# Non-local block on one Trainium2 core: the next image's phi split over ten ticks, and two of ScalarE's DMAs issued by the sync engine

## The chip, the cores and the metric

The kernel runs on one core of one Trainium2 chip. The metric is the device time of one execution in microseconds (us). The engines are TensorE (PE), VectorE (DVE), ScalarE (ACT), GpSimd (POOL) and the sync engine (SP), which here only issues DMAs. A row "SPq" or "ACTq" is a DMA issue in the instruction stream of that engine.

## The reference

The input x is 8 images of 256 channels x 2304 pixels (48 x 48), float32. Cut to what matters:

```
theta = conv1x1(x, w1, b1)        # 128 channels, reshaped to (2304, 128)
phi   = conv1x1(x, w2, b2)        # reshaped to (128, 2304)
g     = conv1x1(x, w3, b3)        # reshaped to (2304, 128)
att   = softmax(theta @ phi, axis=-1)      # 2304 x 2304 per image
y     = (att @ g).reshape(128, 48, 48)
out   = x + conv1x1(y, w4, b4)
```

## The kernel before

**Precision.** Most products are made of three matmuls: each float32 operand is split into a rounded part ("hi", type fp32r) and the rest ("lo"), and hi x hi, lo x hi and hi x lo are added in PSUM (`three`, L435 to L437). So every operand needs a rounding copy and a subtraction somewhere: phi_hi is a cast on VectorE (L760), phi_lo a subtraction on GpSimd (`rest_of_phi`, L396); pt_hi is a copy on ScalarE (L706, L710), pt_lo a subtraction on VectorE (L793, for the block turned by TensorE) and on GpSimd (L414, for the two blocks turned another way).

**Steps and ticks.** An image has 18 blocks of 128 rows of the score matrix. A step takes 3 of them, so an image has 6 steps (s = 0 to 5), and 8 images have 48. A step is written as 18 ticks (t), and each engine runs its own list of work in the order of the ticks; engines wait for each other by semaphores alone. In a step, TensorE makes the scores of the *next* step's three blocks against phi (18 units of 384 columns, two per tick up to tick 5, one per tick up to tick 11), turns one of this step's blocks of probabilities (L557, every second tick), and multiplies the turned probabilities with g (`weigh`, into ps_y) four ticks behind (`LAG`). `weigh` of a pair of ticks waits for pt_lo of that pair from both VectorE (`lo_ready`) and GpSimd (`lo0_ready`). From tick 12 on, steps 0 to 4 also project a chunk of the next image (theta, phi, g; step 2 two chunks); step 5 and the whole last image do not.

**The split of phi.** phi of the next image may replace the rounded phi only when the scores of step s = 4 have read it. Unit 12 + c, at tick 6 + c, is the last one to read chunk c. So step 4 (`SPLIT_STEP`) holds all six splits, at the ticks of `PHI_AT`: on VectorE the cast stands at the end of its tick, and on GpSimd the subtraction stands after that tick's pt_lo (pt_lo comes at odd ticks) and after `rest_of_theta` (th_lo, L387, at tick 12, which waits for VectorE's th_hi, L746). Step 5 then scores against the new phi from its tick 0 (`wait_phi`), and VectorE begins step 5's scores only after GpSimd's last pt_lo of step 4 (`dve.wait_ge(lo0_ready, ...)` at tick 0).

**The two blocks that DMAs turn.** VectorE transposes 32 x 32 squares inside each span (L800, ticks 4 to 9, six spans), and 24 DMAs per step put squares in their places: SP issues 8 for the first block (L279) and 8 for both blocks together (L288); ScalarE issues the 8 remaining squares of the second block (`move_square`, L660), two at tick 11 and one at each of ticks 12 to 17. SP's L288 and ScalarE's first one wait for the sixth transposed span. All 24 count on `block_moved`. ScalarE waits for the full count before its copy at tick 1 of the next step (L710), and then come L706, L710, an exponential, and at tick 4 the copy of y out of PSUM (`copy_y`, L640), which TensorE's first `weigh` of the step (key 0, tick 4) waits for, as it does for GpSimd's pt_lo. Behind the moves, SP's queue holds the load of the residual input, the store of the g chunk, loads of g and of x. Step 5 has the load of the first part of g between L279 and L288.

The exponentials of the next step's third block stand at ScalarE's ticks 12 to 14, and the first of them waits for VectorE's row maximum of tick 11 (L777).

## Time and profile before

| | |
|---|---|
| time, median of 3 runs | 1340.39 us (1339.84 to 1340.87) |
| the profiled execution: its time | 1343.5 us |
| its span, first to last instruction | 1341.7 us |
| granted TensorE clock, mean | 0.995 |
| busy: PE / DVE / ACT / POOL | 95% / 77% / 66% / 60% |
| DMA | 209.79 MB in 134678 packets |

The page gives busy time by engine and by line. The queries used below also give the instructions of one engine in order of time ("timeline": start, duration, line, and in brackets the idle time before it with the releaser), who waited for whom in total, DMA share by stretch, and the chain of work that ended last. A matmul's recorded end overlaps the start of the next.

### The profile page before, as it was taken

The numbers are of one execution on the slowest core, as the hardware profiler recorded it, in microseconds if no ns is written. First come the engines' busy times: TensorE is split into PE (matmuls) and PEld (weight loads), VectorE is DVE, ScalarE is ACT, GpSimd is POOL, SyncE is SP. The second block draws the span as 40 slices with busy tenths as digits, with TensorE's granted clock in tenths as the row PEclk, the third lists the DMA queues.
The fourth block names the chain that finished last, engine by engine and source line by source line (L and its number), as shares of the span: only waits on it lengthen the run. The fifth ranks groups of instructions, "written<-read, shape, count | busy, mean of one in ns | idle before, by whom it ended". The sixth has DMA issues, their size and how long they took to land.

```text
span 1341.7 us, 23234 instructions
## 1 busy us (share of the span) xinstructions
PE 1272.0 (95%) x7632; PEld 1232.3 (92%) x7632; DVE 1032.0 (77%) x2266; ACT 892.1 (66%) x2024; POOL 799.0 (60%) x616
## 2 busy tenths in 40 slices
PE   7699999999999998999989999999999999999996
PEld 7699989999889998999989999899988999888995
DVE  6777788778877788787877877788777877887783
ACT  4566666767666676677666766676657676676674
POOL 2267565666656766567656667466575675744444
PEclk9899999999999999999999999999999999999999
DMA  5656547664486445855557556566656566366444
GB/s 158 156 143 186 154 107 206 165 183 119 119 222 189 131 131 134 242 142 137 157 136 220 140 152 174 146 172 165 157 159 177 141 183 172 107 176 149 123 112 113
DMA packets 134678, 209.79 MB, mean 156 GB/s; under 512 B 22944, under 2 KB 79264, under 8 KB 134560
## 3 DMA queue, kind: packets, MB, share of 16 engines
q1 hardware_dynamic: 102368, 160.76, 45.3%
q10 hardware_dynamic: 32192, 47.54, 12.4%
q8 instruction: 64, 1.05, 0.3%
q14 instruction: 54, 0.44, 0.1%
HBM read 57.21 MB, written 37.75 MB: 71 GB/s over the span
## 4 chain that ended last, share of the span: by engine, by line
PE 61%; DVE 17%; POOL 8%; DMA 4%; SPq 4%; ACT 3%; issue 3%; ACTq 1%
PE ps_s L435 10%; PE ps_s L437 9%; PE ps_s L436 9%; DVE quads L800 8%; PE ps_y L435 8%; PE ps_y L437 7%; PE ps_y L436 7%; DVE prob L771 6%; PE ps_t L557 4%; POOL pt_lo L414 4%; POOL phi_lo L396 3%; PE ps_s L443 3%; DMA prob<-quads 3%; SPq L288 2%; DVE pt_lo L793 2%
## 5 line engine op out<-in xcount | busy, mean ns | idle before, releaser
L414 POOL TENSOR_TENSOR pt_lo<-prob,pt_hi 128x512 fp32r<-128x512 f32 x432 | 555.8, 1293 | 417.9 <-ACT pt_hi L710 417.5
L771 DVE TENSOR_SCALAR_CACHE_REDUCE prob<-ps_s 128x768 f32<-128x768 f32 x432 | 407.9, 947 | 131.0 <-POOL pt_lo L414 69.3
L634 ACT ACTIVATE prob<-prob,neg_max 128x768 f32<-128x768 f32 x432 | 401.8, 930 | 16.6 <-DVE neg_max L777 14.3
L435 PE MATMUL ps_y<-pt_hi,g 128*128 128x384 f32 x864 | 333.4, 386 | 37.3 <-POOL pt_lo L414 27.9
L706 ACT ACTIVATE pt_hi<-ps_t 128x256 fp32r<-128x256 f32 x432 | 164.7, 381 | 286.6 <-PE ps_t L557 160.8
L710 ACT ACTIVATE pt_hi<-prob 128x512 fp32r<-128x512 f32 x432 | 272.0, 630 | 99.2 <-DMA prob<-quads 99.1
L435 PE MATMUL ps_s<-phi_hi,th_hi 128*128 128x384 f32 x864 | 298.9, 346 | 10.7 <-DVE prob L771 9.3
L437 PE MATMUL ps_y<-pt_hi,g 128*128 128x384 f32 x864 | 295.3, 342 | 0.0
L436 PE MATMUL ps_y<-pt_lo,g 128*128 128x384 f32 x864 | 294.7, 341 | 0.0
L436 PE MATMUL ps_s<-phi_lo,th_hi 128*128 128x384 f32 x864 | 292.1, 338 | 0.0
L437 PE MATMUL ps_s<-phi_hi,th_lo 128*128 128x384 f32 x864 | 291.4, 337 | 0.0
L800 DVE STREAM_TRANSPOSE quads<-prob 128x768 f32<-128x768 f32 x288 | 268.7, 958 | 0.7 <-ACT prob L634 0.4
L793 DVE TENSOR_TENSOR pt_lo<-ps_t,pt_hi 128x256 fp32r<-128x256 f32 x432 | 179.8, 418 | 94.3 <-ACT pt_hi L706 94.2
L435 PEld LDWEIGHTS ps_y<-pt_hi,g 128*128 128x128 f32 x864 | 162.8, 188 | 47.1 <-issue 29.5
L435 PEld LDWEIGHTS ps_s<-phi_hi,th_hi 128*128 128x128 f32 x864 | 163.0, 189 | 15.5 <-issue 8.0
L557 PE MATMUL ps_t<-ident,prob 128*128 128x128 f32 x864 | 164.9, 272 | 10.0 <-DVE pt_lo L793 7.1
L436 PEld LDWEIGHTS ps_y<-pt_lo,g 128*128 128x128 f32 x864 | 164.3, 190 | 0.0
L436 PEld LDWEIGHTS ps_s<-phi_lo,th_hi 128*128 128x128 f32 x864 | 163.1, 189 | 0.0
L437 PEld LDWEIGHTS ps_y<-pt_hi,g 128*128 128x128 f32 x864 | 162.7, 188 | 0.0
L437 PEld LDWEIGHTS ps_s<-phi_hi,th_lo 128*128 128x128 f32 x864 | 162.5, 188 | 0.0
L557 PEld LDWEIGHTS ps_t<-ident,prob 128*128 128x128 f32 x864 | 120.3, 141 | 28.6 <-DVE pt_lo L793 11.0
L387 POOL TENSOR_TENSOR th_lo<-th_sum,th_hi 128x384 fp32r<-128x384 f32 x48 | 49.6, 1033 | 93.9 <-DVE th_hi L746 93.9
(90 smaller groups left out, 1345.4 us busy)
## 6 DMA issues: line engine op xcount, KB each, us to landing
prob<-quads SPq DMA_DIRECT2D x384, 144.0 KB, 3.8
prob<-quads SPq DMA_DIRECT2D x384, 72.0 KB, 2.0
prob<-quads ACTq DMA_DIRECT2D x384, 72.0 KB, 3.7
xc<-x SPq DMA_DIRECT2D x48, 384.0 KB, 5.3
g_rows<-g_stage SPq DMA_DIRECT2D x48, 384.0 KB, 4.4
g<-g_rows SPq DMA_DIRECT2D x48, 384.0 KB, 7.0
res<-x SPq DMA_DIRECT2D x48, 384.0 KB, 5.0
out<-res ACTq DMA_DIRECT2D x47, 384.0 KB, 3.3
```

The costliest lines, as they stand in the source:

```text
L387: nc.gpsimd.tensor_tensor(lo, th_sum[:, :], hi.bitcast(F32), ALU.subtract).then_inc(theta_ready, 1)
L414: nc.gpsimd.tensor_tensor(ring_moved(pt_lo, k), moved_pair(s, k), ring_moved(pt_hi, k).bitcast(F32), ALU.subtract).then_inc(lo0_ready, 1)
L435: nc.tensor.matmul(dst, w_pair[0], x_pair[0], start=begin, stop=False)
L436: nc.tensor.matmul(dst, w_pair[0], x_pair[1], start=False, stop=False)
L437: return nc.tensor.matmul(dst, w_pair[1], x_pair[0], start=False, stop=end)
L557: last_mm = nc.tensor.transpose(ps_t[:, (PAIRS * g_step + k) % TURNED, j * MID:(j + 1) * MID], prob[:, s % 2, MOVED, (t + j) * MID:(t + j ...
L634: nc.scalar.activation(prob[:, s % 2, q, cols], prob[:, s % 2, q, cols], ACT.Exp, bias=neg_max[:, s % 2, q:q + 1], accum_out=part_sum[:, s ...
L706: nc.scalar.activation(ring_turned(pt_hi, k), turned_pair(g_step, k), ACT.Copy).then_inc(hi_ready, 1)
L710: nc.scalar.activation(ring_moved(pt_hi, k), moved_pair(s, k), ACT.Copy).then_inc(hi0_ready, 1)
L771: nc.vector.tensor_scalar(prob[:, s % 2, q, part * 2 * UNIT:(part + 1) * 2 * UNIT].rearrange("p (u c) -> p u c", u=2), ps_s[:, at:at + 2, ...
L793: nc.vector.tensor_tensor(ring_turned(pt_lo, k), turned_pair(steps_before, k), ring_turned(pt_hi, k).bitcast(F32), ALU.subtract).then_inc( ...
L800: nc.vector.transpose(quads[:, q, :, k * SPAN:(k + 1) * SPAN, :].rearrange("p b t a -> p t b a"), prob[:, s % 2, q, k * PART:(k + 1) * PAR ...
```

## The change

The six splits of phi in step 4 move from ticks 10, 10, 11, 13, 14, 16 to ticks 8, 10, 12, 14, 16, 17, on VectorE and on GpSimd alike, since both read `PHI_AT`. The two squares that ScalarE issued at tick 11 (`LATE`) are issued by SP instead, right behind its eight L288 issues; ScalarE keeps six, from tick 12. Each is a DMA of 72 KB as before.

```diff
-    PHI_AT = {10: (0, 1), 11: (2,), 13: (3,), 14: (4,), 16: (5,)}
+    PHI_AT = {8: (0,), 10: (1,), 12: (2,), 14: (3,), 16: (4,), 17: (5,)}
...
-    MOVE_AT = {max(TURN_AT) + 2: [(0, 0), (0, 1)]} | {max(TURN_AT) + 3 + i: [divmod(i + 2, QUADS)] for i in range(6)}
-    assert sum(MOVE_AT.values(), []) == [(r, b) for r in range(ALONE) for b in range(QUADS)] and max(MOVE_AT) < BLOCKS
+    LATE = [(0, 0), (0, 1)]
+    MOVE_AT = {max(TURN_AT) + 3 + i: [divmod(i + 2, QUADS)] for i in range(6)}
+    assert sum(MOVE_AT.values(), LATE) == [(r, b) for r in range(ALONE) for b in range(QUADS)] and max(MOVE_AT) < BLOCKS
...
+                for r, b in LATE:
+                    sp.dma_start(prob[b * QUAD:(b + 1) * QUAD, s % 2, MOVED - 1, r * BLOCKS * QUAD:(r + 1) * BLOCKS * QUAD],
+                                 quads[r * QUAD:(r + 1) * QUAD, MOVED - 1, b, :, :].rearrange("p t a -> p (t a)")
+                                 ).then_inc(block_moved, 16)
```

The last lines stand at the end of `move_both`, which SP runs once per step.

## Rows read from the trace of the kernel before

**Rows 1.** Page part 1: busy time, share of the span, instructions.

```profile
PE 1272.0 (95%) x7632; PEld 1232.3 (92%) x7632; DVE 1032.0 (77%) x2266; ACT 892.1 (66%) x2024; POOL 799.0 (60%) x616
```

**Rows 2.** What TensorE waited for: us in total, times, longest.

```profile
PE ps_y L435 <- POOL pt_lo L414: 27.9, 36, 3.4
PE ps_s L435 <- DVE prob L771: 9.3, 11, 1.6
...
PE ps_y L435 <- ACT y_t L640: 3.8, 6, 1.2
```

**Rows 3.** Timeline of TensorE, step 4 of the fourth image into step 5.

```profile
664.81 0.43 PE L435 MATMUL ps_y<-pt_hi,g 128*128 128x384 f32 x1
...
665.43 1.50 PE L443 MATMUL ps_s<-w,xc 128*128 128x128 f32 x12
...
669.85 0.42 PE L435 MATMUL ps_y<-pt_hi,g 128*128 128x384 f32 x1 [0.59 <-POOL pt_lo L414]
...
673.38 0.42 PE L435 MATMUL ps_y<-pt_hi,g 128*128 128x384 f32 x1 [0.95 <-POOL pt_lo L414]
...
676.68 0.42 PE L435 MATMUL ps_y<-pt_hi,g 128*128 128x384 f32 x1 [0.17 <-POOL pt_lo L414]
...
679.89 0.41 PE L435 MATMUL ps_s<-phi_hi,th_hi 128*128 128x384 f32 x1 [0.84 <-DVE prob L771]
```

**Rows 4.** Timeline of GpSimd, the same step.

```profile
660.29 1.29 POOL L414 TENSOR_TENSOR pt_lo<-prob,pt_hi 128x512 fp32r<-128x512 f32 x1
662.78 1.29 POOL L414 TENSOR_TENSOR pt_lo<-prob,pt_hi 128x512 fp32r<-128x512 f32 x1 [1.20 <-ACT pt_hi L710]
666.31 2.03 POOL L396 TENSOR_TENSOR phi_lo<-phi,phi_hi 128x384 fp32r<-128x384 f32 x2 [2.23 <-DVE phi_hi L760]
668.29 1.41 POOL L414 TENSOR_TENSOR pt_lo<-prob,pt_hi 128x512 fp32r<-128x512 f32 x1
...
670.75 1.14 POOL L387 TENSOR_TENSOR th_lo<-th_sum,th_hi 128x384 fp32r<-128x384 f32 x1
...
677.46 1.28 POOL L414 TENSOR_TENSOR pt_lo<-prob,pt_hi 128x512 fp32r<-128x512 f32 x1
```

**Rows 5.** Timeline of VectorE, the same step.

```profile
661.31 1.83 DVE L800 STREAM_TRANSPOSE quads<-prob 128x768 f32<-128x768 f32 x2
...
665.88 0.62 DVE L760 CAST phi_hi<-phi 128x384 fp32r<-128x384 f32 x2
...
668.48 0.55 DVE L741 TENSOR_TENSOR th_sum<-ps_s,b_row 128x384 f32<-128x384 f32 x1
669.06 0.86 DVE L746 CAST th_hi<-th_sum 128x384 fp32r<-128x384 f32 x1
```

**Rows 6.** All casts of phi (L760): duration ns min/median/max, first and last start.

```profile
L760 DVE CAST phi_hi<-phi x48: 340/536/844, 11.2 to 1160.4; 128x384 fp32r<-128x384 f32 x48
```

**Rows 7.** What ScalarE waited for: us in total, times, longest.

```profile
ACT pt_hi L706 <- issue: 119.9, 47, 3.9
ACT pt_hi L710 <- DMA prob<-quads: 99.1, 41, 5.4
ACT prob L634 <- DVE neg_max L777: 14.3, 34, 3.3
```

**Rows 8.** Timeline of SP, step 5 of the fourth image.

```profile
695.56 5.98 SPq L288 DMA_DIRECT2D prob<-quads  x8
```

**Rows 9.** Timeline of ScalarE, the same step: its two issues of tick 11.

```profile
694.72 1.21 ACTq L660 DMA_DIRECT2D prob<-quads  x2
```

**Rows 10.** Windows of that step: us, busy us by engine (instructions), clock, DMA share, GB/s.

```profile
694.00:696.00 2.00, 2.00 (x13) 1.70 (x11) 2.00 (x5) 0.02 (x1) 1.11 (x1) 1.00 0.49 120
696.00:698.00 2.00, 1.40 (x9) 1.12 (x8) 1.65 (x6) 1.83 (x5) 0.00 (x0) 1.00 0.84 228
...
700.00:702.00 2.00, 2.00 (x13) 2.00 (x13) 0.95 (x2) 1.50 (x5) 1.21 (x1) 1.00 1.05 220
```

**Rows 11.** Chain of work that ended last, end of the same step.

```profile
700.88 6.39 DMA prob<-quads
```

## The prediction

> **What bounds the kernel now.** I read the page's busy times first: TensorE is busy for 1272.0 of 1341.7 us [rows 1]. So no edit can win more than the 69.7 us in which it idles, part of which is the start and the end of the program. The second view is the list of what TensorE waited for: the largest entry is GpSimd's pt_lo, 27.9 us in 36 waits, and next VectorE's scores copy, 9.3 us in 11 [rows 2]. The third view tells where: the timeline of TensorE in a step 4, where phi is split. There it goes without a gap until `weigh` of key 8 (664.81), and then stops four times: 0.59, 0.95, 0.17 us for pt_lo, and 0.84 us for the first scores copy of step 5 [rows 3]. That is 2.55 us. Seven of the eight images have such a step (the last has no next image), so this place holds 7 x 2.55 = 17.9 us at most, 1.3% of the time.
>
> The fourth view is GpSimd in the same step [rows 4]. It idles 2.23 us until 666.31, waiting for the first cast of phi, and from there runs without idle to 677.46 + 1.28 = 678.74: six phi_lo of about 1.02 us (2.03 for two), th_lo, and the pt_lo between. All four of TensorE's stops come from that stretch, the last one through VectorE, which starts step 5 only behind the last pt_lo. So GpSimd has a late burst with idle time in front of it.
>
> The other border of a step is set by DMAs. ScalarE waits for the moved squares in 41 steps, 99.1 us [rows 7], but TensorE feels it in few: six times through the copy of y that stands behind that wait (3.8 us), and the longest wait for pt_lo, 3.4 us [rows 2], which is the last step's, where no next scores fill the time. In step 5 of the fourth image the last square is issued by SP at 700.88 and lands 6.39 us later [rows 11].
>
> **The split of phi, step by step.** The work is the same: six casts, six phi_lo. Only its order moves.
>
> Chunk 0 goes to tick 8. VectorE ends the transposition of tick 8 at 661.31 + 1.83 = 663.14 [rows 5]; a cast takes 0.34 us at its shortest [rows 6], and GpSimd stands idle then (its pt_lo of tick 7 ends at 661.58 [rows 4]). So phi_hi is there at 663.5 and phi_lo ends at 664.5. The pt_lo of tick 9, which ran from 662.78, is now queued behind it: 664.5 to 665.8. TensorE's `weigh` of key 8 waits for that pt_lo; with the 0.15 us that lie between a pt_lo's end and its matmul (669.70 to 669.85 [rows 3, 4]) it starts at 665.95 and not at 664.81. **This is a new stall of 1.14 us**, and the theta projection behind it (665.43, 1.50 us [rows 3]) ends at 668.07.
>
> VectorE adds the bias (0.55 us) and casts th_hi (0.34 us if it is like the shortest cast of phi, 0.86 at the row's) [rows 5, 6]: th_hi at 669.0 to 669.5, and th_lo starts on GpSimd at about 669.35, where it started at 670.75 [rows 4]. Chunk 1 and the pt_lo of tick 11 are done by then: the casts of tick 10 end at 665.88 + 0.62 = 666.50 [rows 5], now with one cast moved out in front of them, and two operations of 1.0 and 1.3 us end at 668.8. From th_lo on, both versions run the same set up to the last pt_lo: one th_lo, three phi_lo, three pt_lo. Before it took 678.74 - 670.75 = 7.99 us, so the last pt_lo now ends at 669.35 + 7.99 = 677.34, **1.4 us earlier**. Chunk 5's phi_lo comes behind it, at 678.4; its reader is the sixth unit of step 5, half a microsecond after the fifth, so it is covered as long as the fifth does not start before about 678.
>
> TensorE's own work allows as much: from 664.81 to 679.89 are 15.08 us, less the 2.55 of stalls 12.53; from 665.95 that gives 678.48 for the fifth unit, 1.41 us before 679.89. I take 1.3 us per image, as the cast at tick 8 pushes VectorE's tick 9 by 0.34 us. The bounds are 0.4 (the second rival below) and 1.5. **7 x 1.3 = 9.1 us less.**
>
> **ScalarE's two issues.** They took 1.21 us [rows 9], behind a wait for the last span; the idle time of ScalarE at that place is 119.9 us in 47 steps, 2.55 each [rows 7]. I cost its release at nothing: the copy at tick 12 gets earlier, but behind it comes the exponential of tick 12, which already waits for the row maximum (14.3 us in 34 steps [rows 7]), so ScalarE waits there instead. What hides it is TensorE's work of ticks 12 to 15; no row shows TensorE waiting for that copy directly.
>
> **SP's two issues.** Eight issues take 5.98 us [rows 8], so two take 1.5 us, and all that SP has behind them is issued that much later: the residual load (used in the next step's ticks 14 and 17), the store of g, and at step 5 the second part of g (first read at tick 7 of the next step) and the next x. All have several microseconds, so nothing; without that cover it would be up to 1.5 us a step.
>
> What counts is when the last square lands. The bytes are the same. Two squares are 144 KB, at the 220 GB/s of the loaded stretch 0.67 us. Before they were issued at 694.72, where the DMA engines were busy 0.49 and 0.84 of two windows, which left 2 x 0.51 + 2 x 0.16 = 1.34 us free; from 700 on the share is 1.05, full [rows 10]. So the squares leave a stretch with room and join the tail. Below: 0, if SP's other DMAs use the freed room. Above: 1.5 us, if the tail follows SP's issues one by one. The row it is nearest to is the full window, where bytes and not issues set the pace: at most 0.67, less what the freed room gives back. I take 0.5 us. It falls on TensorE at the six borders of [rows 2] and at the last step: **7 x 0.5 = 3.5 us more**. At the other borders TensorE does not wait for the squares now, and I count nothing.
>
> The Trainium skill, "DMA: Bandwidth & Descriptors", section "Queues, rings and completion order", states that each DMA engine goes round-robin, packet by packet, between the queue rows that have work. By that rule SP's row takes the whole rate when ScalarE's row runs empty, which would again give at most 0.67 us here; the full share in the windows does not contradict it.
>
> **The sum.** The profiled execution took 1343.5 us; 1343.5 - 9.1 + 3.5 = 1337.9. It lies 3.1 us above the median of the runs, so the median becomes 1334.8; I say 1335.
>
> **Rivals.**
>
> *The squares cost nothing* (0.22). The freed room is used, or ScalarE's shorter queue ends its tail earlier. For it: the stretch before the tail is not full. Against it: SP issues at the same pace as before, so there is no DMA to fill the room. Then 1343.5 - 9.1 - 3.1 = 1331.3.
>
> *The casts come too late* (0.13). th_hi's cast ran from 669.06 to 669.92, and GpSimd's pt_lo beside it ended at 668.29 + 1.41 = 669.70 [rows 4, 5]: the cast ended 0.22 us after it, although a cast can take 0.34 [rows 6]. So a cast that meets a running GpSimd operation seems to wait for its end. Before, casts ran ahead of a GpSimd that was behind; with one chunk per two ticks, those of ticks 12, 14 and 16 can come while the pt_lo in front of them runs, and then phi_lo starts about 0.3 us after that pt_lo. Three times 0.3 of the 1.3 is gone, 0.4 stays: 7 x 0.4 = 2.8 less, 3.5 more, 1341.1. Against it: by my times VectorE is still ahead after tick 12, as GpSimd has th_lo to do first.
> The Trainium skill, "SBUF — State Buffer", section "Who interferes with whom", says that a VectorE cast in its two-port mode and a GpSimd operation share one port pair, that the first to come holds it for its whole instruction, and that the other fully blocks. By that rule, with which the end of th_hi's cast agrees, the time would be this rival's.
>
> *The squares cost SP's whole issue time everywhere* (0.12), the case that ends slower. The place is the end of SP's queue, the price 1.5 us at each border where TensorE comes close to the squares: the seven above, and I estimate the four other borders of the last image, which has no projections to fill the time. 11 x 1.5 = 16.5 more, 9.1 less: 1347.8. It decides the sign from (9.1 + 2.7) / 11 = 1.07 us per border. For it: SP's queue issues the last square in step 5 already. Against it: the full windows.
>
> *The forecast*, both terms about as priced: 0.53, with its own range of 1332.5 to 1338.5.
>
> **How the numbers follow.** About 0.2% (2.7 us) is what a measurement here can tell from no change. Faster, below 1337.7: nine tenths of the forecast's 0.53 and all of the first rival, 0.69. Same: the rest of the forecast, most of the second rival and some of the third, 0.19. Slower, above 1343.1: 0.12. The range starts at 1330 (7 x 1.5 us for the split and no cost of the squares is 1329.9) and ends at 1342, which takes in the second rival and leaves most of the third out.
>
> **What would show it.** In the changed profile, a step 4 should have a stop of about 1.1 us at `weigh` of key 8, in front of the theta projection, and the stops at keys 10, 12 and 14 and at the fifth unit all but gone. GpSimd should be idle for short times only between 663.5 and 677.3, and phi_lo should stand behind the last pt_lo. TensorE's wait for pt_lo should fall by some 4 us or more, that for VectorE's copy by about 6, and that for ScalarE's copy of y should rise from 3.8 to about 7. The forecast is wrong if the stall at key 8 is larger than 1.5 us, if GpSimd idles before each phi_lo, or if the last square lands over 1 us later after the last span than it did.

## The result, and the profile after

The changed kernel takes 1325.43 us in the median of four runs (1324.25 to 1326.49); the kernel before, on the same chip, 1340.63 us (1339.84 to 1345.07). The ratio is 0.9881 [0.9865, 0.9897], so 1.2% faster. The profiled execution took 1326.49 us, its span is 1324.6 us, against 1343.5 and 1341.7 before. The forecast was 1335 us with a range from 1330 to 1342: the sign is right, and the time lies below the range. First comes where the 17.1 us of span went (15.2 us by the medians), then what I had priced wrongly.

The busy times on the page after, beside [rows 1]: TensorE does the same work in less span, so the gain is idle time.

```profile
PE 1270.7 (96%) x7632; PEld 1233.8 (93%) x7632; DVE 1023.3 (77%) x2266; ACT 897.1 (68%) x2024; POOL 798.3 (60%) x616
```

The waits of the kernel after (us in total, times, longest), beside [rows 2, 7]:

```profile
ACT pt_hi L711 <- PE ps_t L562: 207.5, 192, 3.2
...
ACT prob L639 <- DVE neg_max L782: 84.7, 50, 3.3
ACT pt_hi L715 <- DMA prob<-quads: 75.5, 38, 5.6
...
PE ps_y L440 <- POOL pt_lo L419: 19.8, 20, 3.2
...
PE ps_s L440 <- DVE prob L776: 4.9, 10, 0.7
...
ACT pt_hi L711 <- issue: 1.9, 1, 1.9
```

Lines from L293 on stand five higher than before, as the four new lines and one more constant push them down. TensorE's wait for pt_lo fell from 27.9 to 19.8 us, that for VectorE's copy from 9.3 to 4.9 (I had said by about 6). TensorE's wait for ScalarE's copy of y fell from 3.8 us to 0.2; I had said that it would rise to about 7. ScalarE no longer idles 119.9 us behind its own issues, but waits 84.7 instead of 14.3 us for the row maximum, and 207.5 us for TensorE's turned block, where the row before is:

```profile
ACT pt_hi L706 <- PE ps_t L557: 160.8, 138, 3.7
```

For the moved squares it waits 75.5 instead of 99.1 us.

Step 4 of the fourth image after, TensorE, beside [rows 3]; a bracket is the idle time in front:

```profile
656.89 0.42 PE L440 MATMUL ps_y<-pt_hi,g 128*128 128x384 f32 x1 [0.77 <-POOL pt_lo L419]
...
657.50 1.50 PE L448 MATMUL ps_s<-w,xc 128*128 128x128 f32 x12
...
669.41 0.41 PE L440 MATMUL ps_s<-phi_hi,th_hi 128*128 128x384 f32 x1 [0.44 <-DVE prob L776]
```

Four stops of 2.55 us have become two of 1.21 us, one of them new, at `weigh` of key 8. GpSimd in the same step, beside [rows 4]:

```profile
654.49 1.02 POOL L401 TENSOR_TENSOR phi_lo<-phi,phi_hi 128x384 fp32r<-128x384 f32 x1 [1.85 <-DVE phi_hi L765]
655.46 1.28 POOL L419 TENSOR_TENSOR pt_lo<-prob,pt_hi 128x512 fp32r<-128x512 f32 x1
...
660.15 1.07 POOL L392 TENSOR_TENSOR th_lo<-th_sum,th_hi 128x384 fp32r<-128x384 f32 x1 [0.30 <-DVE th_hi L751]
...
663.55 1.01 POOL L401 TENSOR_TENSOR phi_lo<-phi,phi_hi 128x384 fp32r<-128x384 f32 x1
664.52 1.41 POOL L419 TENSOR_TENSOR pt_lo<-prob,pt_hi 128x512 fp32r<-128x512 f32 x1
...
666.98 1.29 POOL L419 TENSOR_TENSOR pt_lo<-prob,pt_hi 128x512 fp32r<-128x512 f32 x1
668.23 1.00 POOL L401 TENSOR_TENSOR phi_lo<-phi,phi_hi 128x384 fp32r<-128x384 f32 x1
```

The first phi_lo now starts early, and from th_lo on GpSimd runs without idle to the last pt_lo, which ends at 666.98 + 1.29 = 668.27; the sixth phi_lo stands behind it. VectorE's side of it, beside [rows 5]:

```profile
652.35 1.83 DVE L805 STREAM_TRANSPOSE quads<-prob 128x768 f32<-128x768 f32 x2
654.10 0.32 DVE L765 CAST phi_hi<-phi 128x384 fp32r<-128x384 f32 x1
...
659.70 0.37 DVE L751 CAST th_hi<-th_sum 128x384 fp32r<-128x384 f32 x1
...
664.12 0.66 DVE L765 CAST phi_hi<-phi 128x384 fp32r<-128x384 f32 x1
665.61 0.54 DVE L765 CAST phi_hi<-phi 128x384 fp32r<-128x384 f32 x1
```

The border behind step 5 of that image, beside [rows 8 to 10]: SP's squares and the two new ones (L293), ScalarE's first two, and the windows of the stretch (busy us by engine, clock, DMA share, GB/s). First SP:

```profile
686.02 6.25 SPq L289 DMA_DIRECT2D prob<-quads  x8
692.32 1.25 SPq L293 DMA_DIRECT2D prob<-quads  x2
```

Next ScalarE, with its wait for the full count:

```profile
686.07 1.20 ACTq L665 DMA_DIRECT2D prob<-quads  x2
...
695.96 0.63 ACT L715 ACTIVATE pt_hi<-prob 128x512 fp32r<-128x512 f32 x1 [3.32 <-DMA prob<-quads]
```

And the windows:

```profile
688.00:690.00 2.00, 1.04 (x7) 0.92 (x6) 0.42 (x1) 2.00 (x6) 0.96 (x1) 1.00 0.99 297
690.00:692.00 2.00, 2.00 (x15) 1.97 (x13) 0.95 (x2) 1.03 (x3) 1.68 (x2) 1.00 1.04 262
692.00:694.00 2.00, 2.00 (x14) 2.00 (x12) 1.10 (x3) 0.39 (x1) 0.86 (x1) 1.00 1.05 257
```

What to see: SP's last issue ends later than before, as expected, at 692.32 + 1.25 = 693.57, which is 9.35 us after the last transposed span's end (684.22), against 6.85 us before (701.54 and 694.69). But the full windows move 257 to 297 GB/s where [rows 10] had 220, at a share of 0.99 to 1.05. The bytes are the same; the rate of a full stretch is not. This is one border: over the six, the squares move 245 GB/s from 4 to 8 us after that end, against 229 before.

**Where the time went, step by step.** From the trace I take the start of the first L557 matmul (L562 after) of each of the 48 steps; a step lasts to the next one's. Summed by kind in us, steps 1 to 5 over the first seven images, step 0 over the second to the seventh, the rest apart. The names are those of the experiments below: e1 the split alone, e2 the squares alone, e3 all eight squares on ScalarE from tick 12, e4 SP's later loads held, e5 two small DMAs, e6 the two squares left out, e7 the residual load later, e8 and e11 the split moved again, e9 ScalarE's order rotated by two quarters, e10 the two squares in front of SP's eight, e12 the third block's exponentials later, f1 the order rotated by one, f2 the source quarters swapped, f3 and f4 the rotation in the changed and in the fastest kernel.

```
                    first   step 1  step 2  step 3  step 4  step 5  step 0  last image:
                    step                                           (x6)    0      1-4    5, end
before              30.99   182.07  207.79  181.78  195.91  184.12  159.75  25.88  97.76  28.18
after               30.08   181.77  205.81  181.78  191.08  177.61  156.73  25.11  97.79  29.44
e1_phi_only         31.76   182.43  207.38  181.78  191.13  177.64  158.57  25.02  97.82  29.65
e2_squares_only     30.35   181.77  205.91  181.78  195.74  183.54  157.13  24.66  97.80  28.78
e3_act_from_12      31.12   181.77  206.09  181.78  195.83  185.66  157.81  25.00  99.29  27.80
e9_rotated          29.53   182.63  209.31  181.78  196.27  183.52  156.95  24.68  97.80  29.42
e8_split_earlier    29.28   181.77  205.89  181.78  187.51  180.38  156.68  24.71  97.79  29.82
e11_split_tuned     30.61   181.77  205.92  181.79  187.58  175.77  157.30  24.97  97.80  27.16
f1_rot_one          30.55   181.77  207.13  181.78  196.90  183.45  155.81  24.68  97.80  29.67
f2_src_swapped      31.75   181.98  208.20  181.79  196.02  183.49  157.05  24.80  98.49  29.01
f3_after_rot        31.92   181.77  205.84  181.78  191.19  177.54  159.56  25.41  97.79  27.42
f4_best_rot         31.01   182.08  205.97  181.78  187.54  166.19  164.96  24.89  93.38  29.53
e12_split_and_exp   30.42   182.09  205.88  181.79  187.64  166.20  158.87  23.74  95.13  30.74
```

After against before: steps 4 and 5 give 4.83 + 6.51 = 11.3 us, step 2 gives 2.0 us, the steps that follow an image border 3.02 + 0.77 = 3.8 us. The first step and the last one differ by a microsecond or more between kernels that do the same there, so I read nothing into them.

**What a border costs.** For step 0 of the second to the seventh image I set the landing of the last square, counted from the step's start, beside the length of the step, in us:

```
before         landing    4.42   5.36   4.61   4.97   4.39   3.50
               step      26.43  27.37  26.63  26.97  26.38  25.97
after          landing    3.91   4.25   3.94   4.10   4.19   3.77
               step      26.07  26.27  25.97  26.25  26.20  25.97
e9_rotated     landing    3.44   3.13   4.97   3.17   3.46   3.28
               step      25.97  25.97  27.11  25.97  25.97  25.97
f3_after_rot   landing    3.07   3.36   5.44   4.86   3.37   5.04
               step      25.97  25.97  27.60  26.99  25.97  27.07
f4_best_rot    landing    5.53   5.20   5.99   5.04   5.97   5.23
               step      27.51  27.21  27.98  27.03  27.98  27.25
```

A step 0 lasts 25.97 us as long as the last square lands within some 4.0 us of its start, and what lies beyond comes on top nearly one to one (5.36: 1.4 more; 4.42: 0.46). So the border has a cover of 4.0 us, the landing before exceeded it in five of six images, and after by 0.3 us at most.

### The profile page after: what moved, and what is told of

Its sections match the earlier page's. It is cut to its first block, busy times and chain, and to the rows that moved or that the text cites. A ratio compares the mean times of both kernels' runs of the same rounds, so it can differ in the third digit from the quotient of the medians.

```text
span 1324.6 us, 23234 instructions
## 1 busy us (share of the span) xinstructions
PE 1270.7 (96%) x7632; PEld 1233.8 (93%) x7632; DVE 1023.3 (77%) x2266; ACT 897.1 (68%) x2024; POOL 798.3 (60%) x616
## 3 DMA queue, kind: packets, MB, share of 16 engines
q8 instruction: 64, 1.05, 0.3%
## 4 chain that ended last, share of the span: by engine, by line
PE 70%; DVE 16%; POOL 7%; issue 2%; DMA 2%; ACT 1%; SPq 1%; ACTq 0%; DVEq 0%
PE ps_s L440 11%; PE ps_s L441 11%; PE ps_s L442 11%; PE ps_y L440 9%; PE ps_y L442 8%; PE ps_y L441 8%; DVE quads L805 7%; DVE prob L776 5%; PE ps_t L562 5%; PE ps_s L448 4%; POOL pt_lo L419 4%; POOL phi_lo L401 2%; DVE pt_lo L798 1%; DMA xc<-x 1%; PE ps_o L440 1%
## 5 line engine op out<-in xcount | busy, mean ns | idle before, releaser
L639 ACT ACTIVATE prob<-prob,neg_max 128x768 f32<-128x768 f32 x432 | 401.7, 930 | 87.3 <-DVE neg_max L782 84.7
L440 PE MATMUL ps_y<-pt_hi,g 128*128 128x384 f32 x864 | 334.4, 387 | 25.9 <-POOL pt_lo L419 19.8
L715 ACT ACTIVATE pt_hi<-prob 128x512 fp32r<-128x512 f32 x432 | 271.3, 628 | 76.1 <-DMA prob<-quads 75.5
L711 ACT ACTIVATE pt_hi<-ps_t 128x256 fp32r<-128x256 f32 x432 | 164.3, 380 | 215.6 <-PE ps_t L562 207.5
L562 PE MATMUL ps_t<-ident,prob 128*128 128x128 f32 x864 | 165.6, 273 | 10.1 <-DVE pt_lo L798 7.2
L562 PEld LDWEIGHTS ps_t<-ident,prob 128*128 128x128 f32 x864 | 120.1, 141 | 29.4 <-DVE pt_lo L798 11.0
```

The lines of the kernel that those rows point to most:

```text
L440: nc.tensor.matmul(dst, w_pair[0], x_pair[0], start=begin, stop=False)
L562: last_mm = nc.tensor.transpose(ps_t[:, (PAIRS * g_step + k) % TURNED, j * MID:(j + 1) * MID], prob[:, s % 2, MOVED, (t + j) * MID:(t + j ...
L639: nc.scalar.activation(prob[:, s % 2, q, cols], prob[:, s % 2, q, cols], ACT.Exp, bias=neg_max[:, s % 2, q:q + 1], accum_out=part_sum[:, s ...
L711: nc.scalar.activation(ring_turned(pt_hi, k), turned_pair(g_step, k), ACT.Copy).then_inc(hi_ready, 1)
L715: nc.scalar.activation(ring_moved(pt_hi, k), moved_pair(s, k), ACT.Copy).then_inc(hi0_ready, 1)
```

## The experiments

The first three take the change apart. The kernel before ran beside each group on the same chip, with medians of 1342.24, 1342.35, 1342.77 and, for the last four (f1 to f4), 1341.27 us.

**The split alone.**

```diff
-    PHI_AT = {10: (0, 1), 11: (2,), 13: (3,), 14: (4,), 16: (5,)}
+    PHI_AT = {8: (0,), 10: (1,), 12: (2,), 14: (3,), 16: (4,), 17: (5,)}
```

> The new ticks for phi's split alone; all eight squares stay with ScalarE as before. If the gain in steps 4 and 5 of the changed kernel (28.0 to 27.3 us and 26.2 to 25.4 us per image) is the split's alone, this run is 7 x 1.5 = 10.5 us faster than before, about 1330; the stops at the borders after step 5 (3.8 us in 6 waits for ScalarE's copy of y) stay. If part of it came from ScalarE's free tick 11, the gain is nearer to the forecast's 9.1 us or below it.

Measured: 1331.15 us, 0.9912 [0.9892, 0.9932]; span 1330.6, 11.1 us less. In the table steps 4 and 5 have it (-4.78 and -6.48); the other columns differ by up to 1.5 us up and down and sum to about nothing. Its waits:

```profile
ACT pt_hi L706 <- issue: 116.6, 47, 4.4
ACT pt_hi L710 <- DMA prob<-quads: 104.0, 41, 4.8
...
PE ps_y L435 <- POOL pt_lo L414: 19.8, 21, 3.1
...
PE ps_s L435 <- DVE prob L771: 5.5, 11, 0.7
...
PE ps_y L435 <- ACT y_t L640: 2.2, 4, 1.2
```

pt_lo and the scores copy are as in the changed kernel, ScalarE's issue time and the waits for squares as before. So the split is worth 11.1 us, and 6.0 us of the change's 17.1 come with the squares by these spans; by the medians it is 11.1 of 15.2, which leaves the squares 4.1.

**The squares alone.**

```diff
-    MOVE_AT = {max(TURN_AT) + 2: [(0, 0), (0, 1)]} | {max(TURN_AT) + 3 + i: [divmod(i + 2, QUADS)] for i in range(6)}
+    LATE = [(0, 0), (0, 1)]
+    MOVE_AT = {max(TURN_AT) + 3 + i: [divmod(i + 2, QUADS)] for i in range(6)}
...
+                for r, b in LATE:
+                    sp.dma_start(prob[b * QUAD:(b + 1) * QUAD, s % 2, MOVED - 1, r * BLOCKS * QUAD:(r + 1) * BLOCKS * QUAD],
```

> The two squares issued by SP alone; phi is split at the old ticks. The forecast's theory: the last square lands later and TensorE waits more at seven borders, 3.5 us slower, about 1344. The rival, from the trace of the changed kernel, where the last square lands 0.6 to 1.3 us earlier after the last span: 5 to 7 us faster, about 1334, with the six waits for the copy of y gone.

Measured: 1334.67 us, 0.994 [0.9919, 0.9961]; span 7.2 us less. I had put 3.5 us more on this part. By the table: step 2 gives 1.9 us, step 0 gives 2.6. These are two gains, and the next experiments separate them: one could come from ScalarE (a free tick 11), from fewer or cheaper DMAs at the tail, or from what SP's later queue pushes back.

**All eight squares on ScalarE, from tick 12.**

```diff
-    MOVE_AT = {max(TURN_AT) + 2: [(0, 0), (0, 1)]} | {max(TURN_AT) + 3 + i: [divmod(i + 2, QUADS)] for i in range(6)}
+    MOVE_AT = {max(TURN_AT) + 3: [(0, 0), (0, 1)], max(TURN_AT) + 4: [(0, 2), (0, 3)]} | {max(TURN_AT) + 5 + i: [divmod(i + 4, QUADS)] for i in range(4)}
```

> As before, but ScalarE issues its eight squares at ticks 12 (two), 13 (two) and 14 to 17, and none at tick 11; SP issues none of them. Theory one, that ScalarE's free tick 11 is what pays: the same gain as with the two squares at SP, 5 to 7 us. Theory two, that ScalarE's queue of squares got shorter and the loads behind SP's squares came later: no gain, within 2 us of before, and the last square lands as late as before (12 us after the last span at the borders of steps 5 and 0).

Measured: 1342.04 us, 1.0003 [0.999, 1.0016]. No change in sum, but not in its parts: tick 11 is free, and step 2 falls to 206.09 as in all kernels without issues there, while the copy behind the doubled issues of ticks 12 and 13 comes late: steps without a projection lose it again (step 5 +1.5, last image +1.5). One such step, TensorE:

```profile
697.98 0.41 PE L435 MATMUL ps_y<-pt_hi,g 128*128 128x384 f32 x1 [1.27 <-POOL pt_lo L414]
```

Here is a first term that I had at nothing: ScalarE's issues of tick 11 are felt by TensorE.

**Next the tail.** If the border's gain came from loads that SP now issues later, keeping them away from the squares should give it, or more.

```diff
+                    sp.wait_ge(block_moved, 16 * MOVES * (STEPS * n + s + 2))
```

This stands in SP's list behind the squares, in front of the load of g's second part and of the residual input.

> As before (ScalarE issues eight squares, two at tick 11), but SP waits for all squares to land before it issues what stands behind its own: the second part of g, the residual load, the store of g. Theory two in its second half, that those loads take DMA time from ScalarE's last squares: the last square lands about 1 us earlier, the waits for the copy of y fall below 1 us, 3 to 6 us faster. Theory one, or a shorter ScalarE queue as the cause: landing and time unchanged, within 2 us.

Measured: 1364.23 us, 1.016 [1.0136, 1.0185]. By the mean of each kind of step, the last square lands 0.7 to 2.1 us earlier after the last transposed span at five of an image's six places and 0.4 us later at the sixth, but everything behind the wait is late: SP itself waits, and GpSimd for x.

```profile
POOL x_hi L373 <- DMA xc<-x: 76.0, 34, 4.2
...
PE ps_y L436 <- POOL pt_lo L415: 42.6, 47, 2.4
```

The same question without a wait that blocks the queue, in two ways. The residual load one step later, behind the loads of x and g:

```diff
+                if not first:
+                    load_res(*(divmod(STEPS * n + s - 1, STEPS) + (IMAGE * divmod(STEPS * n + s - 1, STEPS)[0],)))
...
-                load_res(n, s, row)
+                if not has_next(s, last):
+                    load_res(n, s, row)
```

> As before, but the residual load, which stood right behind SP's squares, is issued in the next step, behind its loads of x and g. If loads behind the squares compete with ScalarE's last squares: the last square lands earlier in steps where the residual load came first (steps 1, 2, 4: 11.9 us before, below 11.3), while at the border of step 0 the loads of g still stand there, so TensorE gains little there: 0 to 2 us faster. If they do not compete, no change in the landing.

Measured: 1341.11 us, 0.999 [0.998, 1.0]. The last square lands earlier where the residual load stood behind it (10.78, 10.82 and 11.42 us for steps 1, 2 and 4, against 11.90, 11.85 and 12.03), so these loads do compete; at the image border, where the time is made, it lands as before (12.30 for 12.29). And the delay alone, by two DMAs of 128 bytes that SP issues behind the squares (SP also waits for the pair of the step before, long landed):

```diff
+                for r in range(2):
+                    sp.dma_start(spare[:, r, 0:1], b2c[r * QUAD:(r + 1) * QUAD, 0:1]).then_inc(spare_moved, 16)
```

> As before, with two DMAs of 128 bytes each issued by SP right behind its squares: SP's following loads come later by two issues, and nothing else moves (ScalarE keeps eight squares). If the later loads are why the last square lands earlier in the changed kernel: it lands 0.6 us or more earlier than before at the borders of steps 5 and 0 (12.4 and 12.3 us after the last span before), the waits for the copy of y fall below 1.5 us (3.8 before), 2 to 4 us faster. If the shorter ScalarE queue is why: landing and time as before, within 1 us.

Measured: 1341.49 us, 0.9992 [0.9983, 1.0]. Pushing SP's later queue back by two issues gives nothing, nor does moving the residual load. Fewer bytes could still be it. So the two squares are left out entirely, on ScalarE and on SP:

```diff
-    MOVES = (QUADS + ALONE) * QUADS
+    MOVES = (QUADS + ALONE) * QUADS - 2
...
+                for r, b in ():
```

> The two squares are left out altogether (the second block's probabilities keep two squares untransposed, so the output is not the reference's), ScalarE issues six from tick 12, phi is split at the old ticks. The loads behind SP's squares keep their old time. If the later loads are why, the last square lands at most the two squares' own 0.67 us earlier than before, and later than with the two at SP (11.6 us at the border of step 0). If the shorter ScalarE queue is why, it lands as early as with the two at SP or earlier, and the time is that of the squares-only run (0.994 of before) or below.

Measured: 1333.92 us, 0.9935 [0.9923, 0.9947], against 0.994 [0.9919, 0.9961] with the two squares at SP. So two squares at SP's end cost nothing that can be told from leaving them out, and the gain goes with what ScalarE's queue does: six squares from tick 12 on in place of eight from tick 11. The place of the two in SP's list doesn't matter much either; here they stand in front of SP's eight:

```diff
+                for r, b in LATE:
+                    sp.dma_start(prob[b * QUAD:(b + 1) * QUAD, s % 2, MOVED - 1, r * BLOCKS * QUAD:(r + 1) * BLOCKS * QUAD],
...
                 for r in range(ALONE, QUADS):
```

> The squares alone (old ticks for phi), with the two squares issued by SP in front of its eight larger ones and not behind them. If what pays is that ScalarE's tick 11 and its queue lose two squares, the time is that of the squares-only run (0.994 of before). If their place at the end of SP's queue pays, by what stands behind it, also; if the two at the end cost time as the forecast had it, this one is 1 to 3 us faster than squares-only. Step 2's loss to tick 11 (2 us over the run) is gone in any case.

Measured: 1336.97 us, 0.9957 [0.9942, 0.9972]. Step 0 is at its cover in five of six images.

**The order of ScalarE's squares.** In the kernel before, SP and ScalarE both start behind the last span, and both write the squares in the order of destination quarters 0, 1, 2, 3, 0, 1, 2, 3 (a quarter is 32 partitions). In the changed kernel ScalarE starts 1.9 us later and at quarter 2, so other squares meet. This experiment changes nothing of the kernel before but ScalarE's order, by two quarters:

```diff
+    ORDER = [(r, (b + 2) % QUADS) for r in range(ALONE) for b in range(QUADS)]
+    MOVE_AT = {max(TURN_AT) + 2: ORDER[:2]} | {max(TURN_AT) + 3 + i: [ORDER[i + 2]] for i in range(6)}
```

> As before, but ScalarE issues its eight squares in another order: the squares that go to the destination quarters 2, 3, 0, 1 and again 2, 3, 0, 1, where SP's go to 0, 1, 2, 3. Same ticks, same bytes, same queues. If squares of both queues that go to the same half of the partitions slow each other (packets took 167 to 179 ns in the tail before, 140 to 155 where ScalarE starts later), the packets of the last image fall below 160 ns, the last square lands 0.5 us or more earlier at the borders of steps 5 and 0, and the kernel gains 2 to 4 us. If the targets do not matter: nothing changes, within 1 us.

Measured: 1338.17 us, 0.9956 [0.9939, 0.9974]. The last image is a clean pair, since it has no other loads but the residual one. The kernel before, ScalarE's issues (the first stands 0.03 us behind the last span's end) and the windows from some 3 us after that end:

```profile
1306.99 1.16 ACTq L660 DMA_DIRECT2D prob<-quads  x2
...
1308.81 1.20 ACTq L660 DMA_DIRECT2D prob<-quads  x2
```

```profile
1310.00:1312.00 2.00, 1.04 (x7) 0.79 (x6) 0.42 (x1) 2.00 (x5) 1.27 (x1) 1.00 1.04 226
1312.00:1314.00 2.00, 1.90 (x11) 1.62 (x11) 0.72 (x2) 1.83 (x6) 0.94 (x1) 1.00 1.05 211
1314.00:1316.00 2.00, 1.51 (x9) 1.50 (x10) 0.90 (x4) 0.33 (x1) 1.59 (x2) 1.00 1.06 214
```

And with the order rotated, everything some 3.6 us earlier:

```profile
1303.40 1.16 ACTq L661 DMA_DIRECT2D prob<-quads  x2
...
1305.22 1.21 ACTq L661 DMA_DIRECT2D prob<-quads  x2
```

```profile
1306.00:1308.00 2.00, 1.29 (x8) 1.01 (x7) 0.38 (x2) 2.00 (x7) 1.16 (x1) 1.00 0.95 270
1308.00:1310.00 2.00, 1.74 (x10) 1.73 (x11) 0.72 (x2) 2.00 (x5) 0.64 (x2) 1.00 0.99 267
1310.00:1312.00 2.00, 1.41 (x9) 1.21 (x8) 1.31 (x5) 0.57 (x2) 2.00 (x2) 1.00 0.95 216
```

The issues stand at the same distances (two pairs, 1.82 us apart), the bytes and the queues are the same, and the rate rises from 211 to 226 GB/s at a full share to 267 to 270 at a share of 0.95 to 0.99.

So the order alone changes the pace of the tail in this kernel, and with it step 0: 159.75 to 156.95 us, five of six images at the cover. The gain of step 2 is not there, because ScalarE still issues at tick 11. I read what they do in the rotated kernel at the end of step 1 of the sixth image, ScalarE first:

```profile
905.67 2.80 ACTq L661 DMA_DIRECT2D prob<-quads  x2
908.82 0.39 ACT L707 ACTIVATE pt_hi<-ps_t 128x256 fp32r<-128x256 f32 x1 [4.12 <-issue]
...
913.58 0.63 ACT L711 ACTIVATE pt_hi<-prob 128x512 fp32r<-128x512 f32 x1
```

From 908.82 on ScalarE works without idle through three exponentials and the copies of phi and g, and reaches the copy for key 14 only at 913.58. Then GpSimd's pt_lo waits for it, and TensorE for pt_lo, at the start of step 2:

```profile
915.73 0.42 PE L436 MATMUL ps_y<-pt_hi,g 128*128 128x384 f32 x1 [0.44 <-POOL pt_lo L415]
```

Such a stop stands in five of seven images here and in two before, in none of the changed kernel or of the squares alone.

Its size goes with how long the two issues at the end of step 1 take. Beside e4, seven kernels issue two squares at tick 11 (before, e1, e5, e7, e9, f1, f2), and their traces hold 49 such steps, with pairs of 1.2 to 2.8 us. Where the pair took at most 2.0 us (13 steps), step 2 lasted at most 0.14 us longer than the 29.40 us of the changed kernel; where it took more than 2.2 us (29 steps), at least 0.23 us longer, as in the sixth image before (2.60 us, 0.76 longer). In the changed kernel no single issue at that place takes over 0.9 us.

**The split, moved again.** The new stop at key 8 (0.77 us) comes from phi_lo in front of the pt_lo of tick 9. On top of the changed kernel:

```diff
-    PHI_AT = {8: (0,), 10: (1,), 12: (2,), 14: (3,), 16: (4,), 17: (5,)}
+    PHI_AT = {7: (0,), 9: (1,), 10: (2,), 13: (3,), 15: (4,), 17: (5,)}
```

> The changed kernel with phi's six splits at ticks 7, 9, 10, 13, 15, 17. From the changed kernel's trace: TensorE's stop at the product of key 8 (0.77 us) falls to about 0.1, as GpSimd starts chunk 0 one us earlier, and the stop at the third pair of score units of step 5 (0.45) goes, as one phi_lo less stands between th_lo and the last pt_lo: 7 x 1.1 = 7.7 us faster than the changed kernel, about 1318 (0.983 of before). If the casts at ticks 7 and 9 push VectorE's row maximum and with it ScalarE and the squares, half of that.

Measured: 1323.44 us, 0.9857 [0.9841, 0.9872]. Step 4 gains 3.6 us, but step 5 gives back 2.8: the stop at its fifth unit has grown from 0.44 to 0.80, as TensorE comes earlier now and the last pt_lo still stands behind a phi_lo.

```profile
668.17 0.41 PE L440 MATMUL ps_s<-phi_hi,th_hi 128*128 128x384 f32 x1 [0.80 <-DVE prob L776]
```

With chunk 4 at tick 17 too, behind the last pt_lo:

```diff
+    PHI_AT = {7: (0,), 9: (1,), 10: (2,), 13: (3,), 17: (4, 5)}
```

> The changed kernel with phi's splits at ticks 7, 9, 10, 13, and chunks 4 and 5 both at 17, behind the last pt_lo. In the run with ticks 7, 9, 10, 13, 15, 17 TensorE ran into a stop of 0.8 us at the start of step 5, behind the last pt_lo. With one phi_lo less in front of that pt_lo the stop should go; chunk 5 comes half a us after it is wanted. 7 x 0.5 to 0.8 us less: about 5 us faster than that run, near 0.982 of before. If the sixth score unit waits for chunk 5 instead, 0 to 2 us.

Measured: 1318.83 us, 0.9822 [0.9805, 0.9839]; both steps keep the gain.

**And ScalarE's order, which the split leaves as the next bound.** ScalarE waits for the row maximum in front of the third block's exponentials. With the tuned split, these three one tick later, so that the copies go ahead:

```diff
-    EXP_AT = {unit_tick[UNITS * (q + 1) - 1] + 1 + p: (q, p) for q in range(GROUP) for p in range(PARTS)}
+    EXP_AT = {unit_tick[UNITS * (q + 1) - 1] + 1 + p + (q == GROUP - 1): (q, p) for q in range(GROUP) for p in range(PARTS)}
```

> As the run with chunks 4 and 5 at tick 17, and the three exponentials of the third block one tick later (13 to 15), so that ScalarE does its copy for GpSimd's pt_lo at tick 13 while it waits for the row maximum. In the trace of the changed kernel ScalarE waits 84.7 us for that maximum in 50 steps, and TensorE stops 0.96 us for this pt_lo in each of 12 steps without projections. If that is the chain: 12 x 0.8 = about 10 us faster than the same kernel without it. If the later exponentials push the turned block or the squares instead: 0 to 5 us.

Measured: 1311.85 us, 0.9766 [0.9748, 0.9784], the fastest of all. Step 5 falls by another 9.6 us, steps 1 to 4 of the last image by 2.7: these are the steps without a projection, where nothing covers a late pt_lo. Step 0 gives back 1.6 us. Its waits:

```profile
ACT prob L639 <- DVE neg_max L782: 40.9, 49, 3.3
...
PE ps_y L440 <- POOL pt_lo L419: 4.6, 2, 4.4
...
PE ps_y L440 <- ACT y_t L645: 2.6, 6, 0.8
```

TensorE's wait for GpSimd, 27.9 us at the start, is down to two waits.

**Which order of the squares?** The last four ask whether the distance between the two queues' destinations is what counts. By one quarter in place of two, on the kernel before:

```diff
+    ORDER = [(r, (b + 1) % QUADS) for r in range(ALONE) for b in range(QUADS)]
```

> The kernel before with ScalarE's eight squares rotated by one destination quarter (1, 2, 3, 0 in each half) in place of two. Theory D, the distance between the two queues' destination quarters decides: in the trace of before, ScalarE's square in flight is one quarter behind SP's; rotated by one it is the same quarter, and the pace is not better than before: packets of 170 to 190 ns in the last image, ratio 0.999 to 1.003. Theory O, any order other than the present one helps: packets of 135 to 155 ns, ratio about 0.996, like the rotation by two.

Measured: 1338.27 us, 0.9978 [0.9966, 0.9989]. The destinations as before, but the second source quarter first:

```diff
+    ORDER = [(ALONE - 1 - r, b) for r in range(ALONE) for b in range(QUADS)]
```

> The kernel before with ScalarE's squares in the present order of destination quarters (0, 1, 2, 3, twice), but the second source quarter first. Theory D: destinations are as before, so packets of 175 to 185 ns in the last image and a ratio of 1.000 within 0.2%. Theory S, the quarters read from decide: the pace changes, packets of 155 ns or less and a ratio of 0.996 to 0.998.

Measured: 1341.52 us, 1.0002 [0.9989, 1.0016]. And in the changed kernel, two quarters away from SP:

```diff
+    ORDER = [(0, 0), (0, 1), (1, 2), (1, 3), (1, 0), (1, 1)]
-    LATE = [(0, 0), (0, 1)]
+    LATE = [(0, 2), (0, 3)]
-    MOVE_AT = {max(TURN_AT) + 3 + i: [divmod(i + 2, QUADS)] for i in range(6)}
+    MOVE_AT = {max(TURN_AT) + 3 + i: [ORDER[i]] for i in range(6)}
```

> The changed kernel with ScalarE's six squares going to destination quarters 0, 1, 2, 3, 0, 1 (SP takes the two of quarters 2 and 3 at its end). Its trace shows ScalarE starting 1.9 us after SP, when SP is at quarter 2 and ScalarE too. Theory D: now they are two quarters apart over the whole tail: packets fall from 168 to about 135 ns in the last image, the last square lands at an image border at 11.2 us or earlier instead of 11.65, and the ratio goes from 0.988 to about 0.985. Rival, the changed kernel has all there is to gain, as TensorE no longer waits for the copy of y: the pace rises, but the ratio stays at 0.988.

Measured: 1326.74 us, 0.9884 [0.9856, 0.9912], no gain over the change's 0.9881. Its wait for the copy of y, of which the changed kernel had 0.2 us:

```profile
PE ps_y L441 <- ACT y_t L646: 3.6, 4, 1.4
```

The same edit on the fastest version:

> The version with the tuned split and the third block's exponentials one tick later, with ScalarE's order as in f3_after_rot. It had a ratio of 0.9766 and waited 2.6 us in six steps for the copy of y. Theory D: that wait goes, ratio about 0.974. Rival: it stays at 0.9766 within 0.15%.

Measured: 1317.17 us, 0.9819 [0.9796, 0.9842], slower than without it (0.9766 [0.9748, 0.9784]).

```profile
PE ps_y L441 <- ACT y_t L646: 8.7, 7, 1.8
```

From the traces I took, between 4 and 8.5 us after the last transposed span's end, the mean time of a square's DMA packet (2304 bytes), and the share of these packets that start while the other queue writes to the same destination quarter (a queue's packets taken in the order of its issues). The first is for the last image's steps 1 to 5, the second for these and for seven image borders. The last three columns are, at image borders and after that end, the end of the last packet of SP's squares and of ScalarE's (seven borders), and the landing of the last square (six):

```
                    packet, ns   same quarter, %         SP's last,  ScalarE's   landing,
                    last image   last image   borders    us          last, us    us
before              179          58           34         11.39       10.62       12.29
f2_src_swapped      174          58           34         10.87       10.16       11.80
f1_rot_one          166          42            0         10.02        9.37       10.95
e9_rotated          134           2            8         10.39        9.72       11.21
e3_act_from_12      139           0            7          9.73       11.36       12.23
after               168          55           26         10.81        9.17       11.65
e2_squares_only     165          51           20         10.75        9.10       11.56
e10_sp_first        142           7            7         10.11        8.17       10.97
f3_after_rot        138           0           30         11.08        9.28       11.83
e12_split_and_exp   168          46            3         10.08        8.15       10.82
f4_best_rot         139           1           54         11.02        9.02       11.92
```

That the source quarters decide falls for the packets of the last image (174 ns) and for the time (ratio 1.0002), though the one trace of that run has a step 0 of 157.05 us, less than the 158.57 to 159.99 us of the four traces with the old squares (before, e1, e5, e7). The rotation by one lies between what theories D and O gave for it (166 ns, 0.9978).

In the last image's steps 1 to 5, where SP has no load in front of its second group of squares, theory D holds: 134 to 142 ns in the five kernels in which the two queues seldom write to the same quarter (0 to 7%), 165 to 179 in the six others (42 to 58%). An image border is another meeting of the same orders, because SP has the load of g's first part in front of that group and starts it 0.6 us or more after the span. Counted there, the same rule holds: with a share of 0 to 8% SP's last square ends at 9.73 to 10.39 us, with 20 to 54% at 10.75 to 11.39. So one quarter away, which is not far enough in the last image, is the best order of the first four kernels at the border (0%, landing 10.95). In the rotated changed kernel three of six borders land at 10.70 to 11.00 us and three at 12.50 to 13.07; in those three SP starts its second group 1.28 to 1.77 us after the span in place of 0.62 to 0.87. And the rotation makes the fastest version's landing 1.1 us later, as the share rises from 3 to 54%: there the exponential no longer stands in front of ScalarE's first square, which comes 0.03 us after the span, not 1.9 us. In e3_act_from_12 the landing is that of ScalarE's eight late squares, not SP's.

What is shown, then, is that the meeting of the two queues changes the landing: in four pairs that differ in the order of destinations alone, share and landing go together (before and f1, before and e9, e12 and f4; after and f3 differ little in either). It is not shown that the change lands earlier for this reason: its share at the borders, 26%, is that of other traces with the old squares (21, 28 and 35% in e1, e5 and e7), and e11_split_tuned, with the changed kernel's squares, has 51% and still lands at 11.83 us. The earlier landing itself is no accident of one trace: the four kernels with the old squares land at 11.92 to 12.30 us at the border, and the five with ScalarE's six from 1.9 us after the span (after, e2, e6, e8, e11) at 11.37 to 11.83, with a step 0 of 156.28 to 157.30 us.

The Trainium skill, "SBUF — State Buffer", section "Door 1: The DMA port swizzle (why `[64,N]` ≈ `[32,N]`)", says that partitions 0 to 63 reach one set of eight ports and 64 to 127 the other, and gives about 218 GB/s as the asymptote of eight ports for one transfer. The full windows before, 211 to 226 GB/s, lie near that figure and those of the rotated order, 267 to 270, above it, which fits; no run here separates halves of the partitions from quarters.

## Why the prediction was right or wrong

Of the 11.4 us between the forecast for the profiled execution (1337.9) and its time (1326.49), the split's term has 2.0 and the squares' 9.5 (7.6 by the medians).

**The split, -9.1 us: right in mechanism, a little short.** The changed kernel runs 8.96 us ahead of the one before at this place of the fourth image (the transposition of tick 8 ends at 654.18, not 663.14). With that offset the working's times stand beside the measured: pt_lo of tick 9 to end at 656.84 (656.74), `weigh` of key 8 to start at 656.99 (656.89), th_lo at 660.39 (660.15), the last pt_lo to end at 668.38 (668.27), the fifth unit at 669.52 (669.41). The stop at key 8 came, with 0.77 us instead of 1.14: the work in front of it ended some 0.3 us later than in the row of before, and pt_lo came 0.1 us earlier. The fifth unit starts 679.89 - 8.96 - 669.41 = 1.52 us earlier, at the upper bound of 1.5; I took 1.3, off for a cast that "pushes VectorE's tick 9 by 0.34 us". No such loss is seen here. The stop at the fifth unit did not all but go, as forecast: 0.44 of 0.84 us is left. Measured alone the split is 11.1 us, 1.6 an image, just beyond the bound.

**ScalarE's release, nothing: wrong by about 2 us.** The cover that I named is real: ScalarE waits for the row maximum instead, 84.7 us. But I looked for it in one step alone. At the end of step 1 ScalarE works without a pause from its issues to the copy for key 14, so the late start reaches TensorE at the start of step 2 through pt_lo. And I took the two issues at the 1.21 us of that one step; at the end of step 1 they took 1.99 to 2.60 us in five of seven images of the same trace. The three kernels that issue nothing at tick 11 and keep the rest (the squares alone, the two left out, all from tick 12) have step 2 at 205.83 to 206.09 us, against 207.79.

**SP's issues, nothing: held.** SP's last square is issued 1.5 us later after the last span (8.28 for 6.78, mean of six image borders), and step 3 is the same to 0.01 us.

**The squares' landing, +3.5 us: the step that failed.** Its first sentences, "What counts is when the last square lands" and "The bytes are the same", are right: step 0 grows with that landing beyond 4.0 us. What failed is the step built on them, that two squares more in SP's full tail make it longer by bytes at 220 GB/s ("the full window, where bytes and not issues set the pace": 0.5 us later, "7 x 0.5 = 3.5 us more"). The last square lands 12.29 - 11.65 = 0.64 us *earlier* at an image border, although SP issues its last one 1.5 us later, and the steps behind a border give 3.8 us instead of costing 3.5. I took the 220 GB/s of a full window as a ceiling, and it is none: a share of 1.05 says that the DMA engines were occupied, not that they moved what they can. The same share carries 257 to 262 GB/s after, and the order of the squares alone brings 267 to 270 (e9_rotated). The runs show that the earlier landing comes with ScalarE's six squares from tick 12 in place of eight from tick 11 (e6_drop_two); why it does stays open. A higher rate is not the whole of it: e8_split_earlier and e11_split_tuned move 230 and 229 GB/s in the stretch where the kernel before has 229, and keep the gain of step 0. The rule of the Trainium skill, "DMA: Bandwidth & Descriptors", section "Queues, rings and completion order", which I set beside it, says how a rate is shared out; nothing in my text asked what sets the rate.

**The rivals.** *The squares cost nothing* came nearest, still 5.9 us too slow. *The casts come too late*: its event is there and its price isn't. The casts at 664.12 and 665.61 last 0.66 and 0.54 us and end 0.22 us after the GpSimd operations beside them (663.55 + 1.01 = 664.56 and 664.52 + 1.41 = 665.93), just as th_hi's did in [rows 4, 5]. That agrees with the rule of the Trainium skill, "SBUF — State Buffer", section "Who interferes with whom". But VectorE was a pt_lo ahead, as the argument against the rival had it, so from th_lo on GpSimd waited for none of them. *SP's whole issue time*: excluded, by the earlier landing and by the two small DMAs, which add two issues and change nothing (0.9992 [0.9983, 1.0]).

The range missed because it took nothing as the lower bound of the squares' cost. The first rival had "ScalarE's shorter queue ends its tail earlier" in it, and I priced that at nothing too, without setting the landing beside the length of the steps. In the trace before, the steps behind a border exceed their shortest by 159.75 - 6 x 25.97 = 3.9 us, which could have been read then; the last image's step 0 had 25.88 - 24.68 = 1.2 us more to give, by what e9 and f1 later reached.

What stays open, beside why the change's squares land earlier: 1.7 us of the 6.0 that the squares bring beside the split, by the spans, stand in the first step, which varies from 29.3 to 31.9 us between these kernels, and which I don't assign.

## What to carry to other kernels

A DMA share near 1 is occupation, not rate: before a full stretch is priced by its GB/s, ask which transfers of which queues meet there, and set each landing beside the length of the step that waits for it, which shows the cover. An engine that is relieved of work can fall into its next wait in one kind of step and gain in another, so its waits and the price of its issues must be read in each kind of step, not in one. When a burst on one engine is spread, what is queued first behind the moved piece gets the next stall; moving it once more, with the order of the engine that feeds it, was worth nearly as much again here (ratio 0.9881 to 0.9766).

## What the runs showed of the hardware

Squares of 32 partitions in two queues at once: with ScalarE's order rotated by two quarters a packet of 2304 bytes took 134 ns in the last image, in place of 179, at the same bytes, ticks and queues; 0.44% of that kernel, and nothing or a loss in two others, where the same order made the queues meet in another way. SP's place at the end of the tail is cheap: two further squares there (144 KB, 1.25 us of issue) cost nothing that can be told from leaving them out (0.994 against 0.9935). And a DMA issue of ScalarE is not always 0.6 us: in the kernel before, two took 1.16 to 1.20 us in steps 0 and 3 of every image and up to 2.60 at the end of step 1, with the rotated order up to 2.80 (at 905.67), and there TensorE felt pairs of more than some 2.0 us; no run here gives the reason for the long ones.
